# A routed feed-forward turned round: weights as the stationary operand, streamed by tile, with lists of tokens in bf16

## The chip, the cores and the metric

The kernel runs on one core of a Trainium2 chip. Its time is in device microseconds for one launch. The engines are TensorE (PE; its weight loads are shown as PEld), VectorE (DVE), ScalarE (ACT), GpSimd (POOL) and SyncE (SP, which only issues DMAs here).

## The reference

Two layers work on x of 64 x 32 rows (2048 tokens) of 256 numbers in f32: cross attention to a context of 64 x 257 rows, self attention, and a feed-forward with a router, each added to x after a layer norm. The first feed-forward has 32 small experts, of which each token uses one. The last one has 8 experts and each token uses two:

```
probs = softmax(x @ gate_w.T)
topw, sel = top_k(probs, 2); topw = topw / sum(topw)
gu = einsum('th,efh->etf', x, gate_up_w)       # 256 -> 2 x 1024
gate, up = gu[..., :F], gu[..., F:]
hact = up * gelu(gate, approximate=False)
expert_out = einsum('etf,ehf->eth', hact, down_w)   # 1024 -> 256
out = einsum('eth,te->th', expert_out, combine)
```

## The kernel before, in words

The stages run one after the other, each in a block of its own in which every engine has its own instruction stream, tied by semaphores: the first layer's attentions, its feed-forward (`routed_ffn0`), cross attention (the longest), self attention, and the last feed-forward (`routed_ffn1`).

Both feed-forwards compute only the experts that were chosen. **Routing** goes over four passes of 512 tokens. Each token gets a rank within its expert; the rank is split into a tile number (HI) and a row in the tile (LO). Tiles of 128 slots belong to one expert each; an expert's last tile is padded. There are 48 tiles in the first feed-forward and 39 in the last. DVE makes HI by comparing the rank with 15 thresholds and summing (L1042, L1045; L2005, L2010). Then the **list**, which token sits in which slot, is made on TensorE (`token_list`, L943, L1922): a one-hot of the row, multiplied by the token's number (OHP, made by POOL), is multiplied with a one-hot of the tile (OHT, made by DVE at L1052, L2051), both in f32. In the first feed-forward it is 16 multiplications, in the last 32 (two choices per token). An f32 multiplication is carried out as two passes, each with its own weight load, and the trace shows each pass as a record. DVE copies the list to integers (L1128, L2061), and POOL gathers the rows of each tile with an indirect DMA (L1207, L1816), in order. In the first feed-forward DVE then also prepares the second part of the key weights for cross attention (L1136) before it starts on the tiles.

**The tiles of the last feed-forward** are a second block. All eight experts' weights (3 MB each, 24 MB in all) lie in SBUF: four are loaded while the routing runs, four are issued at the start of the second block. For tile t TensorE transposes the gathered rows (`turn`, pX, L2170), and `gate_up` (pG and pU, L2180) multiplies: the tile's 128 input rows are the stationary operand and 512 columns of the weights move past them, so the result has tokens on the partitions. ACT applies Gelu (L2233), DVE multiplies by up (`gated`, L2296), and the product H must be transposed in eight pieces (`hidden_across`, pH, L2190) and copied out of PSUM by ACT (L2241) and DVE (L2301) before `down` (pY, L2203) can use it as stationary operand. DVE scales the output (`out_rows`, L2308) and POOL adds it to the result in memory with an indirect DMA (L2260). TensorE works one tile ahead:

```
gate_up(t, i)
hidden_across(t - 1, 1 - i)
turn(t + 1, 1 - i)
down(t - 1)
```

DVE's order in a step is across(t-1), rows_across(t+1) (the copy of pX, L2270), out_rows(t-1), gated(t). The first eight tiles are written out, the others run in a loop of two tiles, and the last one stands behind it.

Of the kernel before, what the change touches and what calls it, by code (L numbers as in the profile page):

```python
# [16 lines left out]
F32 = mybir.dt.float32  # L17
U32 = mybir.dt.uint32
BF16 = mybir.dt.bfloat16
# [46 lines left out]
class Carve:  # L66
# [5 lines left out]
    def sb(self, name, shape, dt=F32):  # L72
        n = int(np.prod(shape[1:]))
# [714 lines left out]

class RouterTables:


    def __init__(self, sem, region, dram):
# [3 lines left out]
        self.thresholds, self.tile_no = a.sb("thresholds", [P, TILES]), a.sb("tile_no", [P, TILES0])  # L796
        self.rows, self.row_no = a.sb("rows", [P, P]), a.sb("row_no", [P, TILES])
        self.xn = a.sb("xn", [P, TILES, D])
# [4 lines left out]
                      (self.thresholds[:, :], dram["thresholds"]), (self.tile_no[:, :], dram["tile_no0"]),  # L803
                      (self.rows[:, :], dram["iota128"]), (self.row_no[:, :], dram["row_no"])]
# [7 lines left out]
def routed_ffn0(nc, tag, X, g, dram, nxt, pre):  # L812
# [5 lines left out]
    with ExitStack() as ctx:  # L818
# [5 lines left out]
        RW, RB, IOTA, TRI, TH, TN = pre.router, pre.bias, pre.iota, pre.before, pre.thresholds, pre.tile_no  # L824
# [18 lines left out]
        GH = sb("rank_past", [P, TILES, TILES - 1])  # L843
        HI, LO = sb("rank_tile", [P, TILES]), sb("rank_row", [P, TILES])
        NG = sb("more_than", [P, NE0, TILES - 1])
        NT = sb("tiles_of", [P, NE0])
# [3 lines left out]
        OHP = sb("row_onehot", [P, TILES, P])  # L850
        OHT = sb("tile_onehot", [P, TILES, TILES0])
# [17 lines left out]
        s_lo, s_ohp, s_oht, s_li = sem("rank_rows"), sem("row_onehots"), sem("tile_onehots"), sem("list")  # L869
        s_id, s_e, s_pos = sem("tokens_known"), sem("experts_known"), sem("slots_known")  # L870
# [21 lines left out]
        with nc.Block() as block:  # L892
# [19 lines left out]
            def _(pe):  # L912
# [25 lines left out]
                def token_list():  # L938

                    for t in range(TILES):  # L940
                        pe.wait_ge(s_oht, 1 if t < TILES - TPC else 2)
                        pe.wait_ge(s_ohp, t + 1)
                        mm = nc.tensor.matmul(pI[:, 0:TILES0], OHP[:, t, :], OHT[:, t, :], start=(t == 0),  # L943
                                              stop=(t == TILES - 1))
# [59 lines left out]
            def _(dve):  # L1004
# [31 lines left out]

                def own_rank(c):
# [4 lines left out]
                    step(nc.vector.tensor_tensor(  # L1042
                        GH[:, own(c), :], RO[:, own(c)].unsqueeze(2).to_broadcast([P, TPC, TILES - 1]),
                        TH[:, 1:TILES].unsqueeze(1).to_broadcast([P, TPC, TILES - 1]), ALU.is_ge))
                    step(nc.vector.tensor_reduce(HI[:, own(c)], GH[:, own(c), :], AX.X, ALU.add))  # L1045
# [1379 lines left out]
```

## Time and profile before

| | us |
|---|---|
| runs | 1785.62, 1788.70, 1789.26 |
| median | 1788.7 |
| profiled execution | 1789.11 |
| its span, first to last instruction | 1787.2 |
| TensorE busy | 1572.3 |
| DVE, ACT, POOL busy | 946.7, 752.6, 649.2 |

The mean granted TensorE clock is 0.939 of full speed. The last feed-forward's tile block runs from 1307 us to the end, its routing from 1244. Times of single instructions are from the profiled execution. Matmuls are pipelined: the length of one record is longer than the distance to the next one's start, so distances between starts are what counts.

### The profile page before, as it was taken

The numbers are of one execution on the slowest core, as the hardware profiler recorded it, in microseconds if no ns is written. First come the engines' busy times: TensorE is split into PE (matmuls) and PEld (weight loads), VectorE is DVE, ScalarE is ACT, GpSimd is POOL, SyncE is SP. The second block draws the span as 40 slices with busy tenths as digits, with TensorE's granted clock in tenths as the row PEclk, the third lists the DMA queues.
The fourth block names the chain that finished last, engine by engine and source line by source line (L and its number), as shares of the span: only waits on it lengthen the run. The fifth ranks groups of instructions, "written<-read, shape, count | busy, mean of one in ns | idle before, by whom it ended". The sixth has DMA issues, their size and how long they took to land. (4 is left out here: it accounts for less than half of the span.)

```text
span 1787.2 us, 35858 instructions
## 1 busy us (share of the span) xinstructions
PE 1572.3 (88%) x12302; PEld 1163.8 (65%) x12303; DVE 946.7 (53%) x2563; ACT 752.6 (42%) x1668; POOL 649.2 (36%) x647
## 2 busy tenths in 40 slices
PE   6998765957999999999999998785789999999997
PEld 3665554747788888888888886454655665566554
DVE  2678746427675757575757574476612222222222
ACT  4664521436566666666666664552211111111111
POOL 3567526716433333333333331553612212221221
PEclk9999955989999999999999999797589999999999
DMA  7000051843212222222222220101772111111111
GB/s 233 27 3 2 2 190 41 175 110 100 69 53 67 56 62 58 59 59 59 59 59 59 59 60 26 27 26 71 285 280 44 22 23 21 24 22 22 21 24 12
DMA packets 102730, 119.26 MB, mean 67 GB/s; under 512 B 16386, under 2 KB 95748, under 8 KB 100580
## 3 DMA queue, kind: packets, MB, share of 16 engines
q1 hardware_dynamic: 92068, 99.18, 18.1%
q0 software_dynamic: 10560, 18.70, 6.4%
q8 instruction: 67, 1.10, 0.3%
q14 instruction: 35, 0.29, 0.1%
HBM read 99.99 MB, written 17.86 MB: 66 GB/s over the span
## 5 line engine op out<-in xcount | busy, mean ns | idle before, releaser
L1354 PE MATMUL L1x_pS<-L1x_ctx_t_parts,L1x_queries_to_context 128*128 128x258 f32 x1536 | 211.0, 287 | 13.2 <-DVE L1x_probs L1591 12.2
L1710 POOL TENSOR_TENSOR L1x_ctx_t_parts<-L1x_ctx_t,L1x_ctx_t_parts 128x514 fp32r<-128x514 f32 x64 | 76.6, 1197 | 375.1 <-ACT L1x_ctx_t_parts L1666 375.1
L1354 PE MATMUL L1x_pM<-L1x_qt_parts,L1x_ctx_parts 128*128 128x512 f32 x768 | 196.4, 404 | 17.5 <-DVE L1x_qt_parts L1580 16.3
L1354 PEld LDWEIGHTS L1x_pS<-L1x_ctx_t_parts,L1x_queries_to_context 128*128 128x128 f32 x1536 | 196.2, 190 | 19.4 <-DVE L1x_probs L1591 8.6
L2233 ACT ACTIVATE all_x<-L1fe_pG 128x512 f32<-128x512 f32 x78 | 46.6, 597 | 330.5 <-PE L1fe_pG L2180 330.5
L1354 PEld LDWEIGHTS L1x_pM<-L1x_qt_parts,L1x_ctx_parts 128*128 128x128 f32 x768 | 140.3, 188 | 57.8 <-DVE L1x_qt_parts L1580 17.5
L1679 ACT ACTIVATE L1x_pS<-L1x_pS,L1x_neg_max 128x257 f32<-128x257 f32 x256 | 114.8, 448 | 103.9 <-DVE L1x_neg_max L1573 96.8
L2203 PE MATMUL L1fe_pY<-L1f_w_experts,all_x 128*128 x624 | 144.9, 385 | 9.3 <-ACT all_x L2241 9.2
L2180 PE MATMUL L1fe_pG<-L1f_w_experts,all_x 128*128 x312 | 148.6, 599 | 1.2 <-DVE all_x L2270 1.2
L2180 PE MATMUL L1fe_pU<-L1f_w_experts,all_x 128*128 x312 | 146.8, 593 | 0.0
L2301 DVE COPY all_x<-L1fe_pH 128x512 f32<-128x512 f32 x39 | 27.0, 691 | 226.1 <-PE L1fe_pH L2190 226.1
L1816 POOL DMA_INDIRECT all_x<-x_rows,L1f_token_of_slot x39 | 38.4, 985 | 273.2 <-DVE L1fe_slot_weight L2280 253.5
L2203 PEld LDWEIGHTS L1fe_pY<-L1f_w_experts,all_x 128*128 128x128 f32 x624 | 115.3, 190 | 32.5 <-issue 18.4
L1580 DVE TENSOR_TENSOR L1x_qt_parts<-L1x_pA,L1x_qt_parts 128x512 fp32r<-128x512 f32 x128 | 87.1, 685 | 72.8 <-ACT L1x_qt_parts L1638 72.8
L1573 DVE TENSOR_REDUCE L1x_neg_max<-L1x_pS 128x1 f32<-128x257 f32 x256 | 105.5, 417 | 25.2 <-PE L1x_pS L1354 25.2
L1591 DVE TENSOR_SCALAR L1x_probs<-L1x_pS,L1x_recips 128x256 f32<-128x256 f32 x256 | 112.1, 480 | 5.3 <-DVE L1x_recips L1587 0.2
L2180 PEld LDWEIGHTS L1fe_pU<-L1f_w_experts,all_x 128*128 128x128 f32 x312 | 57.1, 190 | 77.8 <-issue 77.0
L2260 POOL DMA_INDIRECT out<-L1fe_y,L1fe_rows x39 | 61.8, 1586 | 117.4 <-DVE L1fe_y L2308 108.7
L1701 POOL TENSOR_TENSOR L1x_ctx_parts<-L1x_ctx,L1x_ctx_parts 128x512 fp32r<-128x512 f32 x64 | 81.6, 1274 | 51.5 <-ACT L1x_ctx_parts L1672 51.5
L2180 PEld LDWEIGHTS L1fe_pG<-L1f_w_experts,all_x 128*128 128x128 f32 x312 | 59.6, 192 | 60.3 <-issue 58.4
L725 POOL TENSOR_TENSOR L_s<-L_s,L_mx 128x512 f32<-128x512 f32 x48 | 53.1, 1124 | 116.8 <-DVE L_mx L587 116.3
L1527 DVE SCALAR_TENSOR_TENSOR L1x_queries_to_context<-L1x_pS,L1x_queries_to_context 128x256 fp32r<-128x256 f32 x160 | 56.9, 414 | 63.2 <-ACT L1x_queries_to_context L1624 63.1
(272 smaller groups left out, 3059.5 us busy)
## 6 DMA issues: line engine op xcount, KB each, us to landing
L1x_ctx_t<-in_ctxT SPq DMA_DIRECT2D x64, 257.0 KB, 2.7
L1x_ctx<-in_ctx SPq DMA_DIRECT2D x64, 256.0 KB, 2.7
L1f_w_experts<-in_ffn_gu SPq DMA_DIRECT2D x8, 2048.0 KB, 18.4
L1x_ctx_last_rows<-in_ctx_last SPq DMA_DIRECT2D x64, 128.0 KB, 3.1
L1f_w_experts<-in_ffn_d SPq DMA_DIRECT2D x8, 1024.0 KB, 16.1
L0f_w_experts<-in_ffn_w SPq DMA_DIRECT2D x4, 1540.0 KB, 13.1
y_slots<-L0f_y SPq DMA_DIRECT2D x24, 256.0 KB, 4.5
x_rows<-all_x SPq DMA_DIRECT2D x4, 520.0 KB
```

The lines of the kernel that those rows point to most:

```text
L725: nc.gpsimd.tensor_tensor(S[:, t, :, :], S[:, t, :, :], along(MX, t), ALU.subtract).then_inc(s_sub, 1)
L1354: mm = nc.tensor.matmul(out, lhs(x), rhs(y), start=(first and n == 0), stop=(last and n == len(PARTS) - 1))
L1527: ins = nc.vector.scalar_tensor_tensor(out=Gr[:, 1, m, :, h * L:(h + 1) * L], in0=src, scalar=XD ** -0.5, in1=Gr[:, 0, m, :, h * L:(h + 1) ...
L1573: nc.vector.tensor_reduce(NM[:, i, t:t + 1], pS[t][:, 0:SK], AX.X, ALU.max, negate=True).then_inc(s_nm, 1)
L1580: nc.vector.tensor_tensor(PTr[:, 1, k, :], pA[k][:, :], PTr[:, 0, k, :].bitcast(F32), ALU.subtract).then_inc(s_plo, 1)
L1591: nc.vector.tensor_scalar(PRv[:, i, t, :], pS[t][:, 0:KT * P], RC[:, i, t:t + 1], None, ALU.mult).then_inc(s_p, 1)
L1679: nc.scalar.activation(pS[t][:, 0:SK], pS[t][:, 0:SK], ACT.Exp, bias=NM[:, i, t:t + 1], accum_out=SM[:, i, t:t + 1]).then_inc(s_e, 1)
L1701: nc.gpsimd.tensor_tensor(CXr[:, i, 1], CX[:, i, :, :], CXr[:, i, 0].bitcast(F32), ALU.subtract).then_inc(s_cxl, 1)
L1710: nc.gpsimd.tensor_tensor(CTr[:, i, 1, :, 0:SK], CT[:, :, :], CTr[:, i, 0, :, 0:SK].bitcast(F32), ALU.subtract).then_inc(s_ctl, 1)
L2180: mm = nc.tensor.matmul(bank[n][:, :], XST[:, i, k, :], W[:, bass.ds(e * WE + (k * 2 * F1 + off + n * 512), 512)], start=(k == 0), stop=(k ...
L2203: mm = nc.tensor.matmul(pY[:, :], HT[:, f, :], W[:, bass.ds(e * WE + (GU + f * D), D)], start=(f == 0), stop=(f == FT1 - 1))
L2260: pool.indirect_dma_start(out, bass.IndirectOffsetOnAxis(ap=ID[:, t:t + 1], axis=0), Y[:, t % 2, :], None, bounds_check=P + TOK - 1, oob_i ...
```

## The change

**Lists, in both feed-forwards.** OHP and OHT are plain one-hots in bf16. The tile's one-hot is multiplied into two value lists, VAL[..., 0, :] with the partition's number + 1 (ACT, `row_values`) and VAL[..., 1, :] with the number of the token tile (DVE). One bf16 multiplication with 2 x tiles columns gives both sums, and DVE puts them together as 128 x second + first. Both are small whole numbers. HI comes from a rounding by adding and subtracting a large number (`floor_of_tiles`, three small steps) in place of compares and sums. In the last feed-forward DVE makes the row one-hots of the second choice, POOL those of the first. The expert numbers (GE, EF, E32) are made behind the list. In the first feed-forward a padded slot gathers some token's row instead of row 0 (`pads`), the last pass's own rank is worked out before the tile table, and the key weights' second part moves behind the tile loop.

**Gate and up.** A block of 128 x 128 weights is the stationary operand and the tile's 128 input columns move, so the result has hidden units on the partitions, which is how `down` needs it. `hidden_across`, its copies, and the H buffer are gone; ACT writes Gelu's result to HT and `gated` multiplies in place.

**Weights.** The down weights of all experts (8 MB) are loaded during the routing. The gate and up weights (2 MB) are loaded for each tile anew, into a ring of four buffers, by SP, which reads the tile's expert from SBUF. The written-out head has six tiles, the loop four, in eight rounds.

```diff
             def tiles(eng, step, drain):
-                for t in range(NE1):
-                    step(t, t % 2)
-                with eng.Fori(NE1 // 2, NT_ // 2) as j:
-                    step(j * 2, 0)
-                    step(j * 2 + 1, 1)
-                if NT_ % 2:
-                    step(NT_ - 1, 0)
+                for t in range(HEAD):
+                    step(t, t % RING)
+                with eng.Fori(0, ROUNDS) as j:
+                    for n in range(RING):
+                        step(j * RING + (HEAD + n), (HEAD + n) % RING)
+                step(NT_ - 1, (NT_ - 1) % RING)
                 drain(NT_ - 1)
...
                 @block.sync
                 def _(sp):
-                    sp.wait_ge(s_xs[1], 16)
-                    for e in range(EARLY, NE1):
-                        load_expert(sp, e)
+                    def step(t, r):
+                        wait(sp, s_u, 2 * t - 2 * RING + 2)
+                        e = sp.value_load(E32[0:1, bass.ds(t, 1)], min_val=0, max_val=NE1 - 1)
+                        sp.dma_start(WR[r][:, :, :], dram["ffn1_gu"].rearrange("e (k p) n -> p e k n", p=P)
+                                     [:, bass.ds(e, 1)].rearrange("p a k n -> p (a k) n")).then_inc(s_wr[r], 16)
...
-                    def gate_up(t, i):
-                        e = pe.value_load(E32[0:1, bass.ds(t, 1)], min_val=0, max_val=NE1 - 1)
+                    def gate_up(t, r):
+                        pe.wait_ge(s_wr[r], loaded(t, r))
                         pe.wait_ge(s_te, t + 1)
                         for n in range(2):
                             for bank, off, done in ((pG, 0, s_g), (pU, F1, s_u)):
                                 wait(pe, s_ge if bank is pG else s_h, 2 * t + n - 1)
-                                for k in range(KT):
-                                    mm = nc.tensor.matmul(bank[n][:, :], XST[:, i, k, :],
-                                                          W[:, bass.ds(e * WE + (k * 2 * F1 + off + n * 512), 512)],
-                                                          start=(k == 0), stop=(k == KT - 1))
+                                for f in range(FT1 // 2):
+                                    at = off + (n * (FT1 // 2) + f) * P
+                                    for k in range(KT):
+                                        mm = nc.tensor.matmul(bank[n][:, f * P:(f + 1) * P], WR[r][:, k, at:at + P],
+                                                              XST[:, r % 2, k, :], start=(k == 0), stop=(k == KT - 1))
                                 mm.then_inc(done, 1)
...
-                        gate_up(t, i)
-                        first = is_first(t)
-                        if not first:
-                            hidden_across(t - 1, 1 - i)
+                        gate_up(t, r)
                         if not (isinstance(t, int) and t == NT_ - 1):
-                            turn(t + 1, 1 - i)
-                        if not first:
-                            down(t - 1)
+                            turn(t + 1, (r + 1) % 2)
+                        if not is_first(t):
+                            down(t - 1, (r + 1) % 2)
...
-                        if not is_first(t):
-                            across(t - 1)
-                        if not (isinstance(t, int) and t == NT_ - 1):
-                            rows_across(t + 1, 1 - i)
-                        if not is_first(t):
-                            out_rows(t - 1, 1 - i)
-                        gated(t, i)
+                        gated(t, r % 2)
+                        if not (isinstance(t, int) and t == NT_ - 1):
+                            rows_across(t + 1, (r + 1) % 2)
+                        if not is_first(t):
+                            out_rows(t - 1, (r + 1) % 2)
```

The lists, as in the last feed-forward (the first has the same with one choice):

```diff
+                    def floor_of_tiles(part, whole, rows, shift):
+                        step(nc.vector.tensor_scalar(part, rows, 1.0 / P, shift, ALU.mult, ALU.add))
+                        step(nc.vector.tensor_scalar(whole, part, WHOLE, None, ALU.add))
+                        step(nc.vector.tensor_scalar(whole, whole, -WHOLE, None, ALU.add))
...
+                        dve.wait_ge(s_oht, i + 1)
+                        nc.vector.tensor_tensor(
+                            VAL[:, i, :, 1, :], OHT[:, i],
+                            pre.tile_value[:, :].unsqueeze(2).to_broadcast([P, TILES, SLOT_TILES]), ALU.mult
+                            ).then_inc(s_vt, 1)
+                    dve.wait_ge(s_li, 1)
+                    step(nc.vector.tensor_copy(LF[:, :, :], pT[0][0][:, 0:2 * SLOT_TILES].rearrange("p (n k) -> p n k", n=2)))
+                    nc.vector.scalar_tensor_tensor(out=LI[:, :], in0=LF[:, 1, :], scalar=float(P), in1=LF[:, 0, :],
+                                                   op0=ALU.mult, op1=ALU.add).then_inc(s_id, 1)
...
                             for t in range(TILES):
-                                pe.wait_ge(s_ohp, TOP * t + i + 1)
-                                mm = nc.tensor.matmul(pT[0][0][:, 0:SLOT_TILES], OHP[:, i, t, :], OHT[:, i, t, :],
+                                pe.wait_ge(s_ohp if i == 0 else s_ohd, t + 1)
+                                mm = nc.tensor.matmul(pT[0][0][:, 0:2 * SLOT_TILES], OHP[:, i, t, :],
+                                                      VAL[:, i, t].rearrange("p n k -> p (n k)"),
                                                       start=(i == 0 and t == 0), stop=(i == TOP - 1 and t == TILES - 1))
```

## Rows read from the trace of the kernel before

**Rows 1.** Page: chain that ended last by line; two of its groups

```profile
PE L1fe_pY L2203 8%; PE L1fe_pG L2180 8%; PE L1fe_pU L2180 8%; PE L1fe_pH L2190 2%; PE L1fe_pX L2170 1%; POOL out L2260 0%; DVE all_x L2296 0%; ACT all_x L2241 0%; DVE all_x L2270 0%; DVE L1fe_y L2308 0%; POOLq L2260 0%; DVEq L94 0%; DVEq L2294 0%
...
L1354 PE MATMUL L1x_pS<-L1x_ctx_t_parts,L1x_queries_to_context 128*128 128x258 f32 x1536 | 211.0, 287 | 13.2 <-DVE L1x_probs L1591 12.2
...
L2203 PEld LDWEIGHTS L1fe_pY<-L1f_w_experts,all_x 128*128 128x128 f32 x624 | 115.3, 190 | 32.5 <-issue 18.4
```

**Rows 2.** Windows by stage: window, its us, busy us per engine, PEclk, DMA share, GB/s

```profile
1250.00:1307.00 57.00, 37.86 (x171) 35.88 (x170) 30.05 (x187) 10.68 (x24) 30.96 (x37) 0.50 0.66 235
1312.00:1330.00 18.00, 17.28 (x57) 9.63 (x56) 3.66 (x13) 2.97 (x5) 1.89 (x2) 0.99 1.04 395
1330.00:1765.00 435.00, 426.72 (x1529) 257.95 (x1528) 118.78 (x327) 65.26 (x110) 92.27 (x71) 1.00 0.17 32
```

**Rows 3.** Timeline of one tile: start, length, engine, line, names, count [idle before, releaser]

```profile
1401.56 1.88 PE L2180 MATMUL L1fe_pG<-L1f_w_experts,all_x 128*128 x4
...
1402.16 1.28 DVE L2296 TENSOR_TENSOR all_x<-L1fe_pU,all_x 128x512 f32<-128x512 f32 x2
...
1408.43 1.04 PE L2190 MATMUL L1fe_pH<-all_ident,all_x 128*128 128x128 f32 x8
...
1409.30 0.38 PE L2170 MATMUL L1fe_pX<-all_ident,all_x 128*128 128x128 f32 x2
...
1409.92 3.72 PE L2203 MATMUL L1fe_pY<-L1f_w_experts,all_x 128*128 x16 [0.23 <-ACT all_x L2241]
...
1413.47 1.88 PE L2180 MATMUL L1fe_pG<-L1f_w_experts,all_x 128*128 x4
```

**Rows 4.** Timeline of TensorE in windows of some ns: starts within three bursts

```profile
800.28 0.40 PE L1354 MATMUL L1x_pS<-L1x_ctx_t_parts,L1x_queries_to_context 128*128 128x258 f32 x2
...
801.12 0.41 PE L1354 MATMUL L1x_pS<-L1x_ctx_t_parts,L1x_queries_to_context 128*128 128x258 f32 x2
...
341.17 0.38 PE L967 MATMUL L0f_bank<-L0f_xt,L0f_w 128*64 128x128 f32 x2
...
341.71 0.38 PE L967 MATMUL L0f_bank<-L0f_xt,L0f_w 128*64 128x128 f32 x2
...
262.21 0.64 PE L935 MATMUL L0f_bank<-L0f_onehot,L1w_mixed_context 128*128 128x128 f32 x2
...
262.63 0.63 PE L936 MATMUL L0f_bank<-L0f_onehot,L0f_ones 128*128 128x128 f32 x2
```

**Rows 5.** Timeline of the last feed-forward's routing, from 1261 us

```profile
1261.55 0.35 DVE L2005 TENSOR_TENSOR L1f_w_experts<-L1f_w_experts 128x60 f32<-128x60 f32 x2
...
1262.31 0.17 DVE L2012 SCALAR_TENSOR_TENSOR L1f_w_experts<-L1f_w_experts 128x8 f32<-128x8 f32 x1
...
1286.10 1.75 DVE L2051 TENSOR_TENSOR L1f_w_experts<-L1s_tile_no,L1f_w_experts 128x624 f32<-128x624 f32 x2
...
1287.09 13.88 PE L1922 MATMUL L1fr_pT<-L1f_w_experts 128*128 128x39 f32 x64 [6.87 <-DVE L1f_w_experts L2051]
...
1302.03 1.09 POOL L1816 DMA_INDIRECT all_x<-x_rows,L1f_token_of_slot  x1 [11.71 <-DVE L1f_token_of_slot L2061]
```

**Rows 6.** Timeline of the first feed-forward, as its gathers begin

```profile
294.83 2.28 DVE L1136 TENSOR_TENSOR L1w_wk_parts<-L1w_mixed_context,L1w_wk_parts 128x2048 fp32r<-128x2048 f32 x1
...
295.25 2.70 POOL L1207 DMA_INDIRECT L0f_xs<-x_rows,L0f_token_of_slot  x1 [0.30 <-issue]
```

**Rows 7.** Timeline of TensorE at the tile loop's start; DMA issues by tensor

```profile
1308.42 3.78 PE L2180 MATMUL L1fe_pG<-L1f_w_experts,all_x 128*128 x4 [0.61 <-DVE all_x L2270]
...
L1f_w_experts<-in_ffn_gu SPq DMA_DIRECT2D x8, 2048.0 KB, 18.4
...
all_x<-in_x SPq DMA_DIRECT2D x1, 512.0 KB, 3.5
```

**Rows 8.** Timeline of TensorE behind the last tile

```profile
1772.64 1.09 PE L2190 MATMUL L1fe_pH<-all_ident,all_x 128*128 128x128 f32 x8 [1.77 <-DVE all_x L2296]
...
1774.17 3.72 PE L2203 MATMUL L1fe_pY<-L1f_w_experts,all_x 128*128 x16 [0.45 <-ACT all_x L2241]
```

More of the change, by code:

```diff
@@ L823, in routed_ffn0 @@
         XN = pre.xn
-        RW, RB, IOTA, TRI, TH, TN = pre.router, pre.bias, pre.iota, pre.before, pre.thresholds, pre.tile_no
+        RW, RB, IOTA, TRI, TN = pre.router, pre.bias, pre.iota, pre.before, pre.tile_no
         PB, YB = 6, 4
@@ L1159, in across, with row_values @@
                         nc.scalar.copy(XTR[c % 2][:, k, :], pT[c % 2][k][:, :]).then_inc(s_xte, 1)
+                def row_values(n, first, last):
+                    act.wait_ge(s_oht, n + 1)
+                    nc.scalar.activation(VAL[:, first:last, 0, :], OHT[:, first:last, :], ACT.Identity,
+                                         scale=pre.row_no[:, 0:1]).then_inc(s_vp, 1)
                 for c in range(PASSES):
@@ L1797, in routed_ffn1 @@
         DW, W1, E0 = (XP[:, :, D + n] for n in range(3))
-        GU, WE = KT * 2 * F1, KT * 2 * F1 + FT1 * D
-        W = sb("w_experts", [P, NE1 * WE])
-        EARLY = NE1 // 2
-        carve = Carve(W[:, EARLY * WE:NE1 * WE])
+        RING = 4
+        WR = [sb(f"w_gate_up{i}", [P, KT, 2 * F1]) for i in range(RING)]
+        WD = sb("w_down", [P, NE1, FT1 * D])
+        carve = Carve(sb("routing", [P, 10240]))
         XF = XP[:, :, :].rearrange("p t d -> p (t d)")
@@ L1810, in routed_ffn1 @@
         xr = pre.xr
-        s_we = [sem(f"expert{e}_loaded") for e in range(NE1)]
+        s_wd = sem("down_weights_loaded")
         s_xs = [sem(f"rows_gathered{i}") for i in range(2)]
@@ L1988, in weights, with floor_of_tiles @@
                                                 ).then_inc(s_wt, 1)
+                    def floor_of_tiles(part, whole, rows, shift):
+                        step(nc.vector.tensor_scalar(part, rows, 1.0 / P, shift, ALU.mult, ALU.add))
+                        step(nc.vector.tensor_scalar(whole, part, WHOLE, None, ALU.add))
+                        step(nc.vector.tensor_scalar(whole, whole, -WHOLE, None, ALU.add))
                     def own_ranks(c):
@@ L2019, in _ @@
                     moments(*GROUPS[1])
-                    for t in range(1, TILES):
-                        nc.vector.memset(TH[:, t:t + 1], float(t * P))
                     step(nc.vector.memset(CP[:, 0, :], 0.0))
@@ L2090, in _ @@
                     exps(PASSES - 1)
+                    for i in range(TOP):
+                        act.wait_ge(s_oht, i + 1)
+                        nc.scalar.activation(VAL[:, i, :, 0, :], OHT[:, i], ACT.Identity,
+                                             scale=pre.row_no[:, 0:1]).then_inc(s_vp, 1)
                 @block.gpsimd
```

201 lines of the change are left out of this document (92 added, 109 removed).

## The prediction

> **What bounds the kernel now.** I read the chain of work that ended last first [rows 1]: all of its named time is in the last feed-forward, on TensorE (L2203, L2180, L2190, L2170). The windows by stage say why [rows 2]: from 1330 to 1765 us TensorE is busy 426.7 of 435 us at granted clock 1.00, while DVE, ACT and POOL are busy 119, 65 and 92 us. That stage pays for TensorE time one to one. In the 57 us of routing before it the clock is 0.50 (the 1.2 GHz level) and TensorE is busy 38 us: a chain of small steps decides there. Then I took one tile out of the timeline [rows 3]: gate and up start at 1401.56, the transposes of the hidden rows at 1408.43, those of the next input at 1409.30, the down projection at 1409.92, the next tile at 1413.47. So a tile is 6.87 + 0.87 + 0.62 + 3.55 = 11.91 us, and there are 39.
>
> **Gate and up, turned round.** Before, 8 multiplications a tile, each carried out as 2 passes (312 records of pG and as many of pU for 39 tiles), 16 passes of 512 columns at 0.429 us (6.87/16). After, 32 multiplications, 64 passes, each with its own load of 128 weights and only 128 columns to stream. Columns times passes is the same, 8192; what grows is the number of loads, and each has a quarter of the streaming to hide behind. If streaming alone set the pace, a pass would be 0.107 us and nothing would change. The trace has no f32 pass of 128 columns behind a load of 128 at the full clock, so I bound it by neighbours [rows 4]. At L1354 a load of 128 weights with about the same streaming time (258 columns of the one-pass type) repeats every 0.120 us: seven starts in 800.28 to 801.12. At L967 the streaming is exactly that of the new pass, but the load is 64 columns: five starts in 0.54 us, 0.108 to 0.110. At the low clock, L935 and L936 have load and stream as in the new pass: two starts in 0.42 us, 0.21 each, just the streaming time, so the load is hidden whole there. Ends: 0.110 and 0.137 (L1354's row of the page [rows 1], 211.0 us over 1536, drain of each burst included). I take 0.120, the only row at the full clock with a load of 128. 64 x 0.120 = 7.68 us, 0.81 more than 6.87; times 39, +31.6 us.
>
> **The transposes of the hidden rows, their two evacuations and the wait.** From the start of pH to that of pY are 1.49 us; the two pX transposes stay (0.22). 1.27 us goes. With the operand long ready, pY also loses its slow start: its first gap is some 0.09 over the regular 0.216, so 3.46 for 3.55. 1.36 x 38 = -51.7 us. What is late next? Down(t-1) needs the hidden rows of the tile before, written 7 us earlier: nothing. The next input's copy now stands behind gated(t) on DVE, whose second half takes 0.64 us (half of the 1.28 at L2296 [rows 3]) and can start only at the end of gate and up; all of it lies under the 3.46 us of down. Without that cover, in the first tile, it costs that and two gaps, 0.8 us once. At the end [rows 8] PE stood idle 1.77 us, as DVE had put the last gating behind the output of the tile before, and then needed 1.53 us from pH to pY. Both go: -3.3. A regular tile is 7.68 + 0.22 + 3.46 = 11.36 us.
>
> **Gate and up weights by tile.** 2 MB a tile is 185 GB/s over 11.36 us; the trace moved 395 GB/s in 1312 to 1330 with TensorE 17.28 of 18 us busy [rows 2], and a load has three tiles (34 us) before its use. In the steady state I cost it at nothing; the cover is that slack, and beyond 11.4 us per load each microsecond would count 39 times. The gathers and the scatter-adds share the engines, but have a tile or more of room too. Not free is the start: before, tile 0 found its expert loaded and began gate and up at 1308.42 [rows 7]. Now SP can issue only in the second block, after reading the expert's number. A load of 512 KB takes 3.5 us, of which 1.3 at 395 GB/s, so 2.2 is fixed; 2.1 MB takes 5.3 + 2.2 = 7.5. Issued at 1307.1 plus some 0.4 for the register, it lands at 1315.0: +6.6 us. If the four loads issued together share the engines evenly, 8.4 MB take 21.2 + 2.2 us: +22.4. I take the first, though the queue's row (median 18.4 us over eight queued) shows long queueing and doesn't say which way.
>
> **The lists.** In the last feed-forward 64 passes at 0.217 us stand on the path: 1287.09 to 1300.97 [rows 5], and the copy and the first gather (1302.03) wait for them. After, 32 multiplications in bf16. The price of a bf16 pass is not in the trace; as one pass of the old price it is at most 0.217, and half that if a load goes with the bytes. It hardly matters, for DVE now must make two one-hots and two value lists before it: 4 x 0.87 from 1286.10 (two of this size took 1.75), until 1289.6, then the last 16 multiplications, 1.7 to 3.5 us. Each routing pass also gains on DVE: the compares took 0.35 us and their sums about as much, some 0.76 with gaps; they become three small steps like L2012 (0.17, with its gap 0.2), 0.60, and four row one-hots move over from POOL (a guess of 0.7 in all, from L2012 and four times the elements of a small step): +0.6 a pass, 1.5 to 2.4 in all; POOL's own halve and are off the path. One more step before the gather, 0.25. List ready at 1293.5 to 1296 for 1301.0; I take -6.0. The expert numbers, now computed behind the list (1.3 us), end before POOL has issued its two gathers.
>
> In the first feed-forward the same edit falls on 32 passes at the low clock, at 0.217 again 6.9 us, of which some 5 go; against it stand the last pass's own rank now in front (+1.3), two value lists (+1), three more steps (+0.6); the tile count costs 0.6 less. I estimate -2.5. POOL's gathers set the pace behind it, and the second took 2.70 us while DVE made the key weights' second part (2.28 us at 294.83) [rows 6]; the first of the last feed-forward's took 1.09 [rows 5]. That moves behind the tile loop, where DVE waits anyway: -1.5. Together -4.0; ends -2 and -5.5.
>
> **Sum** on the profiled execution's 1789.1 us (span 1787.2 and 1.9 around it; the median of the runs, 1788.7, is 0.4 below it, which I leave out): +31.6 - 51.7 - 3.3 + 0.8 + 6.6 - 6.0 - 4.0 = -26.0, so **1763.1 us**.
>
> **A rule of the Trainium skill** stands against this: "TensorE: Matmul & The Clock Gate", Part 3, The mechanism, says a weight load overlaps a running multiplication only when the row groups differ, and here they are the same. By that page's figure for a load (columns over 1.2, 107 ns, section LDWEIGHTS) a pass would be 107 + 107 ns, the stage 266 us longer in gate and up, and the sum would be near 1997 us. The trace disagrees: 0.120 at L1354 leaves no room for two times 107, and the section Step-by-step of the same page has loads pulled ahead into a background buffer.
>
> **Rivals.**
> (a) *The load hides whole* as at L967: 0.110 a pass, 25 us better, 1738 us. For it: the low-clock pair and the row of 64. Against: L1354. 0.25.
> (b) *The weight loader is the bound* and the kernel is slower: a load of 128 in f32 every 0.137 or more. It decides from 0.130 (26.0 us over 2496 passes). At 0.137 the time is 1806, at 0.145 it is 1826. For it: L1354 is 10 ns over its streaming already. Against: the low clock shows none. 0.13.
> (c) *Loads not hidden at all*, the page's rule as a mechanism of this kernel: mean load 190 ns [rows 1]; at one pass per 0.190 gate and up are 12.16 us, +206 instead of +31.6: 1938. Against it stand all of [rows 4]. 0.04.
> (d) *The four first loads share evenly*: +16, 1779. 0.10.
> My forecast (0.115 to 0.126 a pass): 0.48, its own range 1750 to 1779.
>
> **Range.** From (a) with the better list ends, 1735, to just above no change, 1788; that leaves (b), (c) and a little below, 2 in 10. A measurement of this kernel tells 0.2%, 3.6 us. Faster: forecast, (a), (d) less a few hundredths at their upper edges, 0.79; the same 0.05; slower (b) and (c), 0.16.
>
> **What would show it.** In a tile of the new trace: gate and up 7.7 us (7.0 under (a), over 8.3 under (b)), pX, then pY at once with 3.46; period 11.36. ACT without copies, no pH. PE idle before the first pG 6 to 7 us more than now (22 under (d)). List end 5 to 7.5 us earlier after the stage's start; second gather of the first feed-forward near 1 us. Wrong would make it: a pass over 0.130; PE waiting for weights in the loop; a stall at the loop's branch, now over four tiles.

## The result and the profile after

The changed kernel takes 1735.6 us (median of four runs, 1733.6 to 1737.2) against 1787.5 us before, measured beside it (four runs, 1785.6 to 1789.3): 0.9709 of the time, 95% interval 0.9692 to 0.9726. That is 52 us faster; 26 were forecast. The time lies inside the range, at its lower end, where rival (a) stood (1738). The profiled execution took 1737.2 us, its span is 1735.4.

The stages, from starts of instructions in the two traces (rounded to 0.1; each row begins where the one above ends):

| from ... to | before | after | difference | predicted |
|---|---|---|---|---|
| start, first transpose of the first feed-forward's routing | 247.2 | 250.3 | +3.0 | 0 |
| ..., last multiplication of its list | 44.9 | 39.2 | -5.7 | -2.5 |
| ..., first multiplication of cross attention | 96.4 | 86.3 | -10.1 | -1.5 |
| ..., last of cross attention | 723.6 | 725.0 | +1.5 | 0 |
| ..., first transpose of the last routing | 136.4 | 139.3 | +2.9 | 0 |
| ..., first pX | 58.6 | 49.8 | -8.8 | -6.0 |
| ..., first pG | 1.3 | 9.8 | +8.6 | +6.6 |
| ..., last pass of the last pY | 469.1 | 425.9 | -43.2 | -22.6 |
| ..., end | 9.7 | 9.7 | 0 | 0 |

The page of the changed kernel: the chain that ended last by line, and three groups. Against [rows 1], pH (L2190) is gone, a DMA has entered, and pG's group shows for what: 9.2 us before one of its passes.

```profile
PE L1fe_pG L2223 8%; PE L1fe_pU L2223 8%; PE L1fe_pY L2233 8%; DMA L1f_w_gate_up<-in_ffn_gu 1%; PE L1fe_pX L2211 0%; DMA out<-L1fe_y,L1fe_rows 0%; POOL out L2277 0%; SPq L2198 0%; DVE L1fe_y L2317 0%; SPq L2199 0%; POOLq L2277 0%; POOLq L94
...
L1379 PE MATMUL L1x_pS<-L1x_ctx_t_parts,L1x_queries_to_context 128*128 128x258 f32 x1536 | 212.0, 288 | 13.2 <-DVE L1x_probs L1616 12.2
...
L2223 PE MATMUL L1fe_pG<-all_x,L1f_w_gate_up 128*128 128x128 f32 x1248 | 153.9, 277 | 10.2 <-DMA L1f_w_gate_up<-in_ffn_gu 9.2
...
L1f_w_gate_up<-in_ffn_gu SPq DMA_DIRECT2D x39, 2048.0 KB, 8.1
```

Its windows by stage (columns as in [rows 2]): the first feed-forward's routing with its list, then its tiles, the last routing, the start of the tile block, and its steady state.

```profile
250.30:289.50 39.20, 22.66 (x128) 20.01 (x128) 29.56 (x168) 13.80 (x26) 12.45 (x20) 0.59 0.54 191
289.50:375.80 86.30, 64.28 (x387) 50.51 (x386) 38.40 (x90) 30.52 (x75) 49.09 (x52) 0.86 0.53 158
1242.00:1299.00 57.00, 26.68 (x140) 24.30 (x138) 34.69 (x208) 13.64 (x27) 15.22 (x22) 0.50 0.65 213
1305.00:1323.00 18.00, 16.98 (x137) 16.36 (x137) 4.91 (x15) 1.79 (x3) 1.89 (x2) 1.00 0.93 362
1323.00:1715.00 392.00, 392.00 (x2977) 377.13 (x2977) 99.39 (x289) 43.60 (x73) 92.27 (x71) 1.00 0.61 204
```

In the last line TensorE is busy all of 392.00 us, with weight loads in 377 of them, while 204 GB/s come in beside it: still bound by TensorE, and no wait for weights.

One tile of it, in the timeline (to be held against [rows 3]):

```profile
1386.38 1.95 PE L2223 MATMUL L1fe_pG<-all_x,L1f_w_gate_up 128*128 128x128 f32 x16
1388.16 1.95 PE L2223 MATMUL L1fe_pU<-all_x,L1f_w_gate_up 128*128 128x128 f32 x16
...
1393.53 0.38 PE L2211 MATMUL L1fe_pX<-all_ident,all_x 128*128 128x128 f32 x2
1393.74 3.62 PE L2233 MATMUL L1fe_pY<-L1f_w_down,all_x 128*128 x16
1393.80 0.69 DVE L2311 TENSOR_TENSOR all_x<-L1fe_pU,all_x 128x512 f32<-128x512 f32 x1 [2.88 <-PE L1fe_pU L2223]
1394.40 0.41 DVE L2287 COPY all_x<-L1fe_pX 128x256 f32<-128x256 f32 x1
...
1397.20 0.38 PE L2223 MATMUL L1fe_pG<-all_x,L1f_w_gate_up 128*128 128x128 f32 x2
```

Gate and up take 7.15 us (64 passes of 0.112), pX 0.21, pY 3.46, the tile 10.82. DVE gates the second half and copies pX under pY, as the prediction had it.

The timeline of the last routing's end and of the first tile (before: [rows 5, 7]):

```profile
1278.80 0.81 DVE L2072 TENSOR_TENSOR L1f_routing<-L1s_tile_no,L1f_routing 128x624 bf16<-128x624 f32 x1
...
1280.55 1.21 PE L1944 MATMUL L1fr_pT<-L1f_routing 128*128 128x78 bf16 x16 [8.41 <-ACT L1f_routing L2121]
...
1282.11 1.20 PE L1944 MATMUL L1fr_pT<-L1f_routing 128*128 128x78 bf16 x16 [0.36 <-ACT L1f_routing L2121]
...
1284.66 1.09 POOL L1841 DMA_INDIRECT all_x<-x_rows,L1f_token_of_slot  x1 [7.48 <-DVE L1f_token_of_slot L2083]
...
1289.97 0.66 PE L2211 MATMUL L1fe_pX<-all_ident,all_x 128*128 128x128 f32 x2 [6.66 <-PEq L63]
...
1290.74 3.86 SPq L2199 DMA_DIRECT2D L1f_w_gate_up<-in_ffn_gu  x4
...
1299.80 0.58 PE L2223 MATMUL L1fe_pG<-all_x,L1f_w_gate_up 128*128 128x128 f32 x1 [9.17 <-DMA L1f_w_gate_up<-in_ffn_gu]
```

The list, 13.88 us of multiplications before, is two bursts of 1.2. From the routing's first transpose to the first pG it is 59.9 us before and 59.6 after: what the lists give here, the first weight load takes back.

### The profile page after: what moved, and what is told of

It reads as the page before. It is cut to its first block and busy times, and to the rows that moved or that the text cites. A ratio compares the mean times of both kernels' runs of the same rounds, so it can differ in the third digit from the quotient of the medians.

```text
span 1735.4 us, 38506 instructions
## 1 busy us (share of the span) xinstructions
PE 1520.2 (88%) x13814; PEld 1277.6 (74%) x13815; DVE 933.6 (54%) x2535; ACT 732.9 (42%) x1633; POOL 626.9 (36%) x631
## 5 line engine op out<-in xcount | busy, mean ns | idle before, releaser
L2311 DVE TENSOR_TENSOR all_x<-L1fe_pU,all_x 128x512 f32<-128x512 f32 x78 | 53.9, 692 | 242.1 <-PE L1fe_pU L2223 242.1
L1379 PEld LDWEIGHTS L1x_pM<-L1x_qt_parts,L1x_ctx_parts 128*128 128x128 f32 x768 | 140.2, 188 | 57.9 <-DVE L1x_qt_parts L1605 17.5
L2223 PE MATMUL L1fe_pG<-all_x,L1f_w_gate_up 128*128 128x128 f32 x1248 | 153.9, 277 | 10.2 <-DMA L1f_w_gate_up<-in_ffn_gu 9.2
L2223 PEld LDWEIGHTS L1fe_pG<-all_x,L1f_w_gate_up 128*128 128x128 f32 x1248 | 150.1, 194 | 12.7 <-DMA L1f_w_gate_up<-in_ffn_gu 9.6
L2223 PE MATMUL L1fe_pU<-all_x,L1f_w_gate_up 128*128 128x128 f32 x1248 | 152.5, 275 | 0.0
L2223 PEld LDWEIGHTS L1fe_pU<-all_x,L1f_w_gate_up 128*128 128x128 f32 x1248 | 146.2, 193 | 0.0
L2233 PE MATMUL L1fe_pY<-L1f_w_down,all_x 128*128 x624 | 141.2, 379 | 0.7 <-DVE L1fe_y L2317 0.7
L2233 PEld LDWEIGHTS L1fe_pY<-L1f_w_down,all_x 128*128 128x128 f32 x624 | 115.5, 190 | 15.2 <-issue 1.1
```

The source lines that it names most:

```text
L1379: mm = nc.tensor.matmul(out, lhs(x), rhs(y), start=(first and n == 0), stop=(last and n == len(PARTS) - 1))
L2223: mm = nc.tensor.matmul(bank[n][:, f * P:(f + 1) * P], WR[r][:, k, at:at + P], XST[:, r % 2, k, :], start=(k == 0), stop=(k == KT - 1))
L2233: mm = nc.tensor.matmul(pY[:, :], HT[:, i, f * P:(f + 1) * P], WD[:, :, :].rearrange("p e n -> p (e n)")[:, bass.ds(e * (FT1 * D) + f * D, ...
L2311: nc.vector.tensor_tensor(h, pU[n][:, :], h, ALU.mult).then_inc(s_h, 1)
```

## Experiments

**after_again: the changed kernel as it is, as a control.**

> The changed kernel as it is, as a control beside the next ones on one chip. The profile of the first run had the two attentions 3 us each longer than those of before, with the same instructions; if that is chance of the instruction supply (TensorE idle inside bursts with nothing waited for), the control has other values there and the same in the last feed-forward (tile phase 425.9 us from the first gate to the last down pass). If it belongs to the kernel, the same 3 us are there again.

Ratio 0.9668 (0.9641 to 0.9695), 1732.7 us. First feed-forward's list 39.2, its tiles 85.9, tile block 425.9, last routing 49.7 to pX: as in the first profile. Self attention took 136.2 us instead of 139.3, layer 0 252.7 instead of 250.3. In the 14 traces of this study, with the same code in these stages, layer 0's attentions end between 247.2 and 253.3 us and self attention takes 135.8 to 139.3; the chance part of a span is some 6 us, and single executions are best compared stage by stage.

**no_stream: the changed kernel with only the first four weight loads.** (The other 35 tiles multiply what lies in the ring.)

```diff
-                    tiles(sp, step, lambda t: None)
+                    for t in range(RING):
+                        step(t, t)
...
-                        pe.wait_ge(s_wr[r], loaded(t, r))
+                        pe.wait_ge(s_wr[r], 16)
```

> The changed kernel, but SP loads gate and up weights only for the first four tiles; the other 35 tiles are computed with whatever lies in the ring, so 35 loads of 2 MB are left out. My prediction costs the stream at nothing: 1735.6 us within 2, tile period 10.82 us as in the changed kernel. Rival (the stream slows gathers or weight reads a little at each tile): 10.6 to 10.7 us per tile and 4 to 8 us less in all.

Ratio 0.9654 (0.9635 to 0.9672). The tile block took 425.7 us, against 425.9 with all loads. The block of the changed kernel and its other variants takes 425.2 to 426.6, so no cost of the 35 loads of 2 MB can be told from nothing: the traffic is hidden.

**cols256: the changed kernel with scores over 256 of the 257 context rows** (the last row left out of the scores), to see whether L1354's 0.120 comes from its 258 columns.

```diff
-                            mm = parts(pS[t][:, 0:SK2], ..., lambda y: CTr[:, i, y, k, :], ...)
+                            mm = parts(pS[t][:, 0:256], ..., lambda y: CTr[:, i, y, k, 0:256], ...)
```

> The changed kernel with the scores of cross attention over 256 context rows in place of 257 (two columns fewer per pass; the last row is left out of the scores). It asks why a pass at that line takes 0.120 us where the new gate and up passes with the same loads take 0.112. If the number of columns past 256 costs it, starts there come every 0.107 to 0.112 us; if it is the one-pass number type or its operands, they stay at 0.119 to 0.120.

One execution, 1734.1 us. Two starts of TensorE within a burst, in the timeline of this kernel:

```profile
800.95 0.40 PE L1379 MATMUL L1x_pS<-L1x_ctx_t_parts,L1x_queries_to_context 128*128 128x256 f32 x2
...
802.02 0.41 PE L1379 MATMUL L1x_pS<-L1x_ctx_t_parts,L1x_queries_to_context 128*128 128x256 f32 x2
```

These are nine distances in 1.07 us, 0.119. With no more columns than a gate pass needs streaming time for, this row stays at 0.119 and the gate pass at 0.112. So it is not the two columns; the type of the multiplication (one pass of the other type) or its operands are left. That it isn't the load either stands in the trace of the kernel before: the same line has passes of this type with the same load and 512 columns. Two of their starts in one burst:

```profile
706.54 0.63 PE L1354 MATMUL L1x_pM<-L1x_qt_parts,L1x_ctx_parts 128*128 128x512 f32 x2
...
708.18 0.63 PE L1354 MATMUL L1x_pM<-L1x_qt_parts,L1x_ctx_parts 128*128 128x512 f32 x2
```

Seven distances in 1.64 us, 0.234: twice the columns, twice the time. A load that held up the pass of 258 columns would show less behind 512. So the price goes with the columns streamed in this type. Why it is above the f32 type's for the same streaming time wasn't settled.

**pads_row0: the changed kernel with all padded slots on row 0, as before.**

```diff
-    arr["pad_rows"] = (1 + (np.arange(TILES0)[None, :] * P + np.arange(P)[:, None]) % TOK).astype(np.float32)
+    arr["pad_rows"] = np.zeros((P, TILES0), np.float32)
```

> The changed kernel with only the table of padded rows set to zero, so that a padded slot of the first feed-forward again gathers row 0; instructions are the same. Theory 1 (two thirds of the 6144 gathered rows read one and the same row of memory, and that slows the gathers and the stores behind them): about 9 us slower than the changed kernel, near 1745 us, the stretch from the last gather's issue to the last hidden multiplication back from 8 to some 17 us. Rival (the shorter list and the moved key weights give the first feed-forward's gain): no difference, 1735.6 us within 2. Chances 0.7 and 0.3.

**before_pads: the kernel before with the padded slots alone spread** (three small DVE steps in place of the one that copies the list).

```diff
-                nc.vector.tensor_copy(ID[:, :], pI[:, 0:TILES0]).then_inc(s_id, 1)
+                step(nc.vector.tensor_copy(LF[:, :], pI[:, 0:TILES0]))
+                step(nc.vector.scalar_tensor_tensor(out=PD[:, :], in0=LF[:, :], scalar=0.0, in1=pre.pads[:, :],
+                                                    op0=ALU.is_equal, op1=ALU.mult))
+                nc.vector.tensor_tensor(ID[:, :], LF[:, :], PD[:, :], ALU.add).then_inc(s_id, 1)
```

> The kernel before with one edit: the list's empty slots get some token's row instead of row 0 (two small DVE steps more before the first gather). Theory 1: 9 us less than before, less 0.6 for the steps, so 1779 us, ratio near 0.995. Rival: 0.6 us more, no measurable difference.

The two mirror each other. pads_row0: ratio 0.9721 (0.9701 to 0.9741), the tiles of the first feed-forward 98.0 us instead of 86.3. Against the first ratio of the changed kernel (0.9709) that is no difference; no_stream, measured beside it, has 1730.6 us against its 1743.2, and 86.5 in this stretch. before_pads: ratio 0.9958 (0.9938 to 0.9979), 87.3 instead of 96.4. The gathers themselves, by line, in four kernels in this order: before, before_pads, after, pads_row0.

```profile
L1207 POOL DMA_INDIRECT L0f_xs<-x_rows,L0f_token_of_slot x48: 942/946/2698, 293.7 to 354.5; - x48
...
DMA to landing us min/median/max: 2.9/4.1/13.9
```

```profile
L1213 POOL DMA_INDIRECT L0f_xs<-x_rows,L0f_token_of_slot x48: 942/946/2705, 294.0 to 354.8; - x48
...
DMA to landing us min/median/max: 2.7/3.2/4.9
```

```profile
L1232 POOL DMA_INDIRECT L0f_xs<-x_rows,L0f_token_of_slot x48: 942/946/1800, 291.6 to 351.3; - x48
...
DMA to landing us min/median/max: 2.7/3.0/3.5
```

```profile
L1232 POOL DMA_INDIRECT L0f_xs<-x_rows,L0f_token_of_slot x48: 942/946/1796, 291.6 to 351.3; - x48
...
DMA to landing us min/median/max: 2.8/4.0/15.6
```

POOL issues them at the same pace in each; what differs is how long one takes to land, up to 13.9 and 15.6 us where the pads all read one row, and at most 4.9 and 3.5 where they don't. 4096 of the 6144 gathered rows are pads (48 tiles of 128 slots for 2048 tokens). The late ones come at the end: in the kernel before, the gathers issued before 330 us landed after 5.8 us at most (median 3.5), those behind them after 8.1 in the median. From the last gather's issue to the start of the last hidden multiplication it is 17.5 us before and 19.5 in pads_row0, but 8.7 in before_pads and 8.2 in the changed kernel. That the single row is the cause is shown, as pads_row0 has the changed kernel's instructions; what in the memory or the DMA makes it slow is not.

**old_ffn0: the changed kernel with the whole first feed-forward of before. new_ffn0: the reverse.**

```diff
-def routed_ffn0(...):   of the changed kernel
+def routed_ffn0(...):   of the kernel before
```

> The changed kernel with the whole first feed-forward as it was before, the last feed-forward changed. If the profile's split is right (first feed-forward 16 us shorter between its first transposes and those of cross attention), this is 1735.6 + 16 = 1751.6 us, or some 3 us less, as the attentions around it differed by 7 us in the other direction between the two profiles. By my prediction's term (4 us) it would be 1739.6.

> The kernel before with the whole first feed-forward of the changed kernel (bf16 lists, spread pads, key weights' second part behind the tiles), its last feed-forward as before. If the parts add up: the stretch from the first transpose of that feed-forward to the first of the cross attention is 125 to 126 us (141.3 before, 129.4 with the pads spread alone), and the whole is some 15 us faster than before, ratio near 0.9915. Rival: the spread pads hide the lists' part (DVE sets the pace of the tiles as soon as the gathers are quick): 128 to 129.5, ratio 0.994.

old_ffn0: ratio 0.9734 (0.9716 to 0.9752), list 42.1, tiles 98.8, together 140.9. Its 1744.7 us are under the 1749 to 1752 expected, which were counted from the first 1735.6; they are 14.1 above no_stream, measured beside it, and the stretch is 15.4 above the changed kernel's 125.5. new_ffn0: ratio 0.9916 (0.9892 to 0.9941), list 41.8, tiles 86.2, together 128.1. The whole agrees with the first theory (0.9915), the stretch with the rival's number, and the rival is still not the reason: its 2.7 us sit ahead of the list. The windows of the list's stretch show why, here before, old_ffn0 and new_ffn0 (the changed kernel's stands above, 39.20 us); the clock is the third number from the end.

```profile
247.20:292.10 44.90, 32.45 (x144) 29.95 (x144) 30.45 (x162) 13.35 (x24) 17.32 (x20) 0.50 0.48 168
```

```profile
249.40:291.50 42.10, 27.42 (x144) 25.13 (x144) 30.49 (x162) 13.34 (x24) 17.30 (x20) 0.58 0.51 179
```

```profile
251.30:293.20 41.90, 27.77 (x128) 24.91 (x128) 29.50 (x168) 13.88 (x26) 12.43 (x20) 0.50 0.51 180
```

With the clock at 0.50 throughout it is 44.9 against 41.9, with part of it at the full level (0.58, 0.59) 42.1 against 39.2. So the lists give 3.0 us, and 2.7 more is the clock. It goes with the execution and not with the kernel: pads_row0, with the changed kernel's instructions, has 0.50 and 41.8 us, and before_pads, with the old list, 0.58 and 42.1.

**wk_late: the kernel before with the key weights' second part behind the tile loop.**

```diff
-                dve.wait_ge(nxt.wk_split, 1)
-                nc.vector.tensor_tensor(nxt.wk_parts[:, 1, :, :], ...)
...
+                dve.wait_ge(nxt.wk_split, 1)
+                nc.vector.tensor_tensor(nxt.wk_parts[:, 1, :, :], ...)
```

> The kernel before with one edit: the second part of the key weights is made behind the tile loop of the first feed-forward. My prediction's term: the second gather takes about 1 instead of 2.70 us, 1.5 us less in all. With two thirds of the gathers reading one row and their landing, not their issue, setting the end (17 us from the last issue to the last hidden multiplication), I now expect nothing: the same within 1 us up to cross attention.

Ratio 0.9987 (0.9970 to 1.0004). The 48 gathers were issued in 59.0 us instead of 60.8, but the tiles took 96.1 instead of 96.4: the time went into waiting for the late landings. With the pads spread it wasn't tested alone. new_ffn0's tiles stand 1.1 us under before_pads's (86.2 to 87.3), but the changed kernel's own vary from 85.9 to 87.3 between executions: no gain is shown.

**early_loads: experts' numbers ahead of the list, and the first four weight loads (EARLY = 4) issued by SP while the routing block still runs.**

```diff
+                    step(nc.vector.tensor_tensor(GE[:, :, :], ..., ALU.is_ge))
+                    step(nc.vector.tensor_reduce(EF[:, :], GE[:, :, :], AX.X, ALU.add))
+                    nc.vector.tensor_copy(E32[:, :], EF[0:1, :]).then_inc(s_e, 1)
                     dve.wait_ge(s_li, 1)
...
+                    sp.wait_ge(s_e, 1)
+                    for t in range(EARLY):
+                        load_gate_up(sp, t, t)
```

> The changed kernel with the expert numbers of the last feed-forward made before the wait for the list, and SP issuing the first four gate and up loads inside the routing block as soon as they are known. The first pG waited 9.2 us for its weights. Theory (the wait is issue time plus one load): the loads are issued near the list's end, 7 us before they are now, so the wait shrinks to 1 to 3 us and the kernel is 7 to 8 us faster than the changed one, 1728 us. Rival (8 MB on the way delay the first two gathers, which now compete with them): pX starts 4 or more us later and the gain is under 4 us.

Ratio 0.9658 (0.9632 to 0.9683); 1729.5 us against 1732.7 of after_again, measured beside it, which the intervals don't separate. The stages do. The wait before the first pG is gone (1.3 us from pX, 9.8 after), but the first pX now comes 53.5 us after the routing's first transpose instead of 49.8: net 4.8 us of the 7 to 8 expected.

**early_one, early_two: the same with one and with two early loads** (EARLY = 1, 2).

> The changed kernel with the experts' numbers made ahead of the list and only the first tile's weights issued in the routing block; the other three of the ring are issued at the start of the second block. With all four issued early the wait before the first pG was gone (1.3 us from the first pX to it), but the first pX came 53.5 us after the routing's first transpose, against 49.8 in the changed kernel. Theory A (SP held the block's end, because four loads of 2 MB fill the queue while SP issues them): with one load SP is done at once and the first pX comes after some 50 us, the first pG after 51 to 52, against 59.5 in the changed kernel and 54.8 with four early: about 8 us faster than the changed kernel, some 1725 us. Theory B (the first gather, issued a microsecond after the loads, lands later because they share the DMA engines, and the block's end waits for that): one load of 2 MB delays it nearly as much, pX after 52 to 53 us. Theory C (the gain is lost again because the next three loads, issued later, come late for tiles 1 to 3): first pG at 52, but waits before the gate passes of tiles 1 or 2, end as in the changed kernel.

> The same with the first two tiles' weights issued in the routing block. Theory A: SP is held for the second load's issue only in part, first pX 50 to 51.5 us after the routing's first transpose, between one and four. Theory B: as with one early load. Theory C: no wait for tile 1, at most one for tile 2.

Ratios 0.9654 (0.9622 to 0.9686) and 0.9658 (0.9628 to 0.9687). The first pX came after 53.2 and 53.4 us: one load costs nearly as much as four, so theory A, SP held up by its queue, falls. Nor did tiles 1 to 3 wait (the block took 426.6 and 425.2 us). The first two gathers of the routing, by line, in the changed kernel and with one early load, issued 0.6 us before them:

```profile
L1841 POOL DMA_INDIRECT all_x<-x_rows,L1f_token_of_slot x2: 958/1026/1095, 1284.7 to 1286.1; - x2
...
DMA to landing us min/median/max: 2.8/2.8/2.8
```

```profile
L1847 POOL DMA_INDIRECT all_x<-x_rows,L1f_token_of_slot x2: 952/1024/1095, 1279.1 to 1280.5; - x2
...
DMA to landing us min/median/max: 6.2/6.4/6.6
```

They land 3.4 to 3.8 us later, and pX comes as much later (10.3 us after the start of the last list multiplication instead of 6.9): theory B. The Trainium skill, "DMA: Bandwidth & Descriptors", section "Issuing engines are not separate DMA queues", says that DMAs started by different engines run on the same 16 DMA engines and interleave. The trace agrees: POOL's gathers wait beside SP's load, 6.2 to 6.6 us for 2.8.

**load_first: one early load, and the experts' numbers moved further up, ahead of the tile one-hots**, so that the load is through when the gathers are issued.

```diff
                     first = TB[:, 3, :]
+                    step(nc.vector.tensor_tensor(GE[:, :, :], ..., ALU.is_ge))
+                    step(nc.vector.tensor_reduce(EF[:, :], GE[:, :, :], AX.X, ALU.add))
+                    nc.vector.tensor_copy(E32[:, :], EF[0:1, :]).then_inc(s_e, 1)
```

> As with one early load, but the experts' numbers are made as soon as the first tiles of the experts are known, ahead of the tile one-hots, so that the load is issued some 5 us before the gathers instead of 0.6 before them. With one early load the first two gathers took 6.6 and 6.2 us to land (2.8 in the changed kernel) and the first pX came 10.4 us after the list (7.0). If the gathers are late because they stand behind the 2 MB on the DMA engines: the load is nearly through when they are issued, they land after 3 to 4.5 us, the first pX comes 7.5 to 8.5 us after the list; the list itself is 1.1 us later (three DVE steps in front); first pG 52 to 53.5 us after the routing's first transpose (54.5 with one early load, 59.6 in the changed kernel), about 1 to 2 us faster than with one early load. Rival (any load issued in the block holds its end until it has landed or SP has drained): landing 8.3 us after the issue, that is before the gathers' normal landing, so that it can't be told from the first by pX alone, but the gathers would then have taken 2.8 us as ever in both; if they again take over 6 us with the load already through, contention is not the cause.

1725.3 us, ratio 0.9641 (0.9615 to 0.9667), the fastest of all. The timeline of its routing's end:

```profile
1273.48 0.17 DVE L2076 CAST L1f_tile_expert<-L1f_tile_expert_f 1x39 uint32<-1x39 f32 x1
...
1280.69 1.10 POOL L1847 DMA_INDIRECT all_x<-x_rows,L1f_token_of_slot  x1 [8.51 <-DVE L1f_token_of_slot L2097]
...
1286.01 0.66 PE L2219 MATMUL L1fe_pX<-all_ident,all_x 128*128 128x128 f32 x2 [6.66 <-PEq L63]
```

The load, issued as soon as SP had the number, landed after 7.5 us; the gathers took 2.8 and 2.9 us again and pX came 6.9 us after the last list multiplication's start. First pG 52.1 us after the routing's first transpose, against 59.6 in the changed kernel: 7.5 us. As a ratio it can't be told from the control's (the intervals overlap); the stage shows it.

## Why the prediction was half right

**The step that failed: the gate and up pass, 0.120 us.** It was +31.6 us; the runs show 7.15 us for 64 passes, 0.112, where 6.87 stood before: 0.28 x 39 = +10.9. That is 20.7 us of the 26 by which the forecast missed. I had chosen the neighbour with a load of 128 weights, L1354, over the one with the same type and the same columns, L967 (0.108 to 0.110, load of 64), and over the low-clock pair with both. The 10 ns over its streaming that I gave to the load belong to its type or operands: they stay with two columns less (cols256) and grow with the columns at the same load (0.234 for 512).

**What I overlooked.** "The trace has no f32 pass of 128 columns behind a load of 128 at the full clock" is wrong, by my own [rows 3]: the transposes of the hidden rows, L2190, are such passes, eight starts in 0.87 us, 0.109. They are transposes, one pass each, and their loads are quicker, so they are a bound from below:

```profile
L2190 PEld LDWEIGHTS L1fe_pH<-all_ident,all_x x312: 138/140/143, 1324.8 to 1773.3; 128*128 128x128 f32 x156
```

Their load lasts 0.140 us, that of gate and up 0.190. And the low-clock pair doesn't show "just the streaming time": at the same clock 64 passes of the list with only 39 columns took 13.88 us [rows 5], 0.217 each, as much as those with 128. With so few columns it is the load that sets the pace, so load and streaming cost about the same there. At the full clock (1.00 from 266.7 to 268.5 us) the changed kernel has such a row, in its first routing, 32 columns behind the full load:

```profile
266.73 0.50 PE L936 MATMUL L0f_bank<-L1w_mixed_context,L0f_xt_routed 128*128 128x32 f32 x3
...
267.62 0.50 PE L936 MATMUL L0f_bank<-L1w_mixed_context,L0f_xt_routed 128*128 128x32 f32 x3
```

Eight distances in 0.89 us, 0.112, the gate pass's own pace with a quarter of its columns. So the load seems to set the pace of gate and up, at 3 ns above the 0.109 of the rows with a quicker load. This is read from rows and not tested apart.

**Rival (a)**, 0.110, came nearest in price (0.25 was given to it, 0.48 to the forecast), though the load is hidden only as far as it is no longer than the streaming. That its 1738 us are so near is partly luck: with 0.112 the sum is 1742.4, and the pads, which had no price, gave most of another 8.6. **Rival (b)**, loader the bound, may be right in its mechanism, but its price, 0.130 and more, falls at 0.112. **Rival (c)**, loads not hidden at all, asked for 0.190 and falls by the same number. The rule behind it, in the Trainium skill, "TensorE: Matmul & The Clock Gate", Part 3, The mechanism, lets a load overlap a running multiplication only where row groups differ. The trace disagrees: 0.112 us a pass on the same row group, with weight loads shown in 377 of 392 us in which TensorE never stopped.

**Transposes, copies and the wait:** right. pY comes right behind pX with 3.46 us, and the rest of the tile is as worked out. With the pass set to 0.112 the prediction's own sum gives 425.8 us for the block; it took 425.9. Small misses cancel: at the second tile's start 1.02 us instead of 0.8, and in front of the last pY TensorE waited 0.66 us for DVE to empty pY, one buffer for two downs in a row, which the tail's -3.3 had left out:

```profile
1718.08 3.62 PE L2233 MATMUL L1fe_pY<-L1f_w_down,all_x 128*128 x16
1722.36 3.72 PE L2233 MATMUL L1fe_pY<-L1f_w_down,all_x 128*128 x16 [0.66 <-DVE L1fe_y L2317]
```

**Streaming at nothing:** right, by no_stream. **The first load:** +8.6 for +6.6. It is issued 0.8 us after pX (0.4 taken) and lands after 9.0 us (7.5 taken). 7.5 is what the load took in load_first, where no other load was behind it; here three more follow at once, and 210 and 420 GB/s in the windows 1290 to 1295 and 1295 to 1300 us are some 3.1 MB for the 2.1 of this load, so they share a little. Rival (d), four loads sharing evenly, falls: 9.0, not 23.

**The lists:** -8.8 for -6.0 in the last feed-forward. From its first transpose DVE reached the tile one-hots after 38.6 us (1278.80), 37.5 before: +1.1 for 1.5 to 2.4. The four steps took 3.2 us for 3.5, and the last 16 multiplications were over 1.3 us later, for 1.7 to 3.5. Each term was a little too dear; these were read from the trace and not tested apart. In the first feed-forward -3.0 for -2.5, at equal clock.

**The first feed-forward's pads: not priced.** The edit stood in the description ("a padded slot gathers some token's row instead of row 0") and got no term. It is worth 9.1 us in the kernel before (before_pads, its two extra steps included), 11.7 in the changed one (pads_row0). The wrong thought was that POOL's issue sets the pace behind the list: it does until the end, where the last hidden multiplications started 17.5 us after the last issue. A question to the trace, how long each gather takes to land (2.9 to 13.9 us), would have shown it before. The key weights' move, -1.5 forecast, is nothing by itself (wk_late), and with the pads spread no gain is shown.

**Chance.** Layer 0 and the other attentions were 7.4 us longer in this one profile, and the first routing 2.7 shorter by the clock. Neither belongs to the change: pads_row0, with the same instructions, has 247.6, 725.1 and 136.1 us for the attentions, and 41.8 for the routing at 0.50. after_again shows it for self attention alone; its layer 0 is longer still and its routing has the higher clock again.

The balance: forecast -26.0; pass -20.7; pads and key weights together -8.6; clock of the first routing -2.7; list there -0.5; last routing -2.8; first load +2.0; attentions +7.4; the rest of the block +0.1. Sum -51.8, the difference of the spans.

## What to carry to other kernels

When an operation seems to be missing from the trace, look at the transposes too, take as neighbour the row that shares its type and columns, and price load and streaming apart: a row with few columns shows the load, one with many the streaming. Turning a multiplication so that its result lands where the next one needs it was worth the whole transposition (1.36 us a tile) for 0.28 us of more loads. Look at the landing times of gathers, not only at how fast they are issued, and never let thousands of unused slots read one row. A large load belongs ahead of the small transfers that a chain waits for, early enough to be through, or behind them.

## What the hardware showed that was not expected

- Gathers of which two thirds of the rows are one and the same row land in up to 13.9 to 15.6 us; with the same slots spread over 2048 rows, in at most 3.5 to 4.9.
- An f32 pass with a load of 128 x 128 weights repeats every 0.112 us at the full clock, with 128 columns and with 32 alike, with weight loads shown in 377 of 392 us of gate and up; a transpose of 128 columns repeats every 0.109. A one-pass multiplication of the other type with the same load repeats every 0.119 with 256 columns and every 0.234 with 512.
- 16 bf16 multiplications with 78 columns took 1.2 us at granted clock 0.50, where 32 f32 passes of 39 columns took 6.9 (half of the 13.88 in [rows 5]).
- The same code gets the full clock in part of the first routing in some executions (0.59) and not in others (0.50): 2.7 us.
- Gathers issued half a microsecond behind one 2 MB load land after 6.2 to 6.6 us instead of 2.8.
